# A decoder on one core: token rows fetched from another engine's queue, and the maxima of the cross attention one slot sooner

## What was changed

The fetch of a tile's token rows moves from the GpSimd queue (`pool_rows`) to the SyncE queue (`sp_rows`), at the same slot and rank, and it now waits for the table of tiles there, which `sp_weights` no longer does by itself. `pe_maxima` and `act_maxima` of a cross-attention unit begin at slot 5 of the unit and no longer at slot 6. The first three score rounds of unit 32 wait for all score maxima of unit 31, and before them the program waits for both halves of the maxima rows of unit 31.

```diff
             if g == 2 * B:
+                pe.wait_ge(maxrows_placed.sem, maxrows_placed.at(g - 1, NT))
                 pe.wait_ge(hiding_placed, 16 * 2 * NT * LANES)
             for r in range(U.n):
                 bank = score_bank(g, r)
                 if U.kind == "ctx":
                     context_banks[r % 3].take(pe)
                     context_banks[r % 3].until(max_taken.sem, max_taken.at(g, r + 1))
-                elif g == 2 * B and r < 3:
-                    context_banks[scores_ready.at(g, r) % 3].take(pe)
+                elif g and U.kind != units[g - 1].kind and r < 3:
+                    pe.wait_ge(max_taken.sem, max_taken.at(g, 0))
...
-                    (0, 0, pe_scores), (U.n + 1 + (U.kind == "ctx"), 2, pe_maxima), (U.attend, 1, pe_attend),
+                    (0, 0, pe_scores), (U.n + 1, 2, pe_maxima), (U.attend, 1, pe_attend),
...
-                    (U.n + 1 + (U.kind == "ctx"), 1, act_maxima), (U.attend, 0, act_attend), (U.outputs - 1, 1, act_outputs))
+                    (U.n + 1, 1, act_maxima), (U.attend, 0, act_attend), (U.outputs - 1, 1, act_outputs))
...
-            def pool_rows(pool, j):
+            def sp_rows(sp, j):
                 if j % HALF_TILES == 0:
                     half = j // HALF_TILES
                     for q in range(half * HB + HB - 2, half * HB + HB):
-                        pool.wait_ge(scattered.sem(q), scattered.at(q))
-                    pool.wait_ge(table_ready, half + 1)
+                        sp.wait_ge(scattered.sem(q), scattered.at(q))
+                    sp.wait_ge(table_ready, half + 1)
                     if half == 0:
-                        pool.wait_ge(tok_by_dve.sem, tok_by_dve.at(last))
+                        sp.wait_ge(tok_by_dve.sem, tok_by_dve.at(last))
                     else:
-                        pool.wait_ge(res_ready.sem, res_ready.at(last))
-                b = pool.value_load(tile_place[0:1, j:j + 1], min_val=0, max_val=HALF_BLOCKS - 1)
+                        sp.wait_ge(res_ready.sem, res_ready.at(last))
+                b = sp.value_load(tile_place[0:1, j:j + 1], min_val=0, max_val=HALF_BLOCKS - 1)
                 if j >= LANES:
-                    pool.wait_ge(rows_turned.sem, rows_turned.at(j - LANES))
-                pool.dma_start(rows_of(j)[:].rearrange("p n c -> p (n c)"),
+                    sp.wait_ge(rows_turned.sem, rows_turned.at(j - LANES))
+                sp.dma_start(rows_of(j)[:].rearrange("p n c -> p (n c)"),
                              blocks[j // HALF_TILES][bass.ds(b, 1)].rearrange("o p f -> p (o f)")).then_inc(rows_loaded.sem(j), 16)
                 yield
 
             def sp_weights(sp, j):
                 lane = j % WEIGHTS
-                if j % HALF_TILES == 0:
-                    sp.wait_ge(table_ready, j // HALF_TILES + 1)
                 e = sp.value_load(tile_expert[0:1, j:j + 1], min_val=0, max_val=E - 1)
...
             def sp_stages(sp):
-                return slots(sp, (-7, 4, sp_weights))
+                return slots(sp, (-9, 3, sp_rows), (-7, 4, sp_weights))
...
-            def pool_stages(pool):
-                return slots(pool, (-9, 3, pool_rows))
-
-            return sp_stages, pe_stages, act_stages, dve_stages, pool_stages
+            return sp_stages, pe_stages, act_stages, dve_stages, lambda pool: []
```

## What the kernel has to compute

```python
x = _layernorm(x + _L0_attn_ref(x, ...))              # causal, 16 heads of 8 channels
x = _layernorm(x + _L0_xattn_ref(x, ctx_768, mask_BxS_bk0, ...))
x = _layernorm(x + _L0_ffn_ref(x, ...))

# _L0_ffn_ref
for l in range(L):                                    # L = 2
    x = x + _attn(_ln(x, ln1_w[l], ln1_b[l]), ...)
    h = _ln(x, ln2_w[l], ln2_b[l])
    moe = _token_moe if l % 2 == 0 else _seq_moe
    x = x + moe(h, ...)
# _token_moe: top 2 of 8 experts for each token; expert e:
#   gelu(h @ w1[e] + b1[e]) @ w2[e] + b2[e], weighted and summed
```

## The kernel as it stood

| what | before |
|---|---|
| time, median of 3 runs | 1329.9 us (1321.83 to 1331.52) |
| time of the profiled execution | 1329.9 us |
| its span | 1328.2 us |
| TensorE matmul (PE) busy | 1214.7 us, 91% |
| VectorE (DVE) busy | 925.7 us, 70% |
| ScalarE (ACT) busy | 803.5 us, 60% |
| GpSimd (POOL) busy | 710.7 us, 54% |
| chain that ended last, by engine | PE 65%, DVE 12%, SyncE queue 6%, issue 5% |

### One profiled run, no edit

The page is one execution under the profiler, slowest core; times in us unless marked ns, Lnnn a source line. Parts: engine busy times, 40 slices in busy tenths (PEclk is TensorE's granted clock), DMA queues, the critical chain, the costliest instruction groups (busy, mean ns, idle before and its releaser), DMA issues.

```text
span 1328.2 us, 30592 instructions
## 1 busy us (share of the span) xinstructions
PE 1214.7 (91%) x9884; PEld 989.8 (75%) x9884; DVE 925.7 (70%) x2791; ACT 803.5 (60%) x1629; POOL 710.7 (54%) x1279
## 2 busy tenths in 40 slices
PE   2999999998887789999999899999999999989996
PEld 1777777777665567777777799898677777769896
DVE  5789999989777788888995222125788888635553
ACT  3567777766665366666666556564666666655452
POOL 4355555565331146777777531332677775445553
PEclk9899999998987789999998899999899999979998
DMA  4687777525665445554451777787565666355773
GB/s 108 183 230 230 222 224 205 130 69 150 177 168 160 119 122 130 132 133 125 130 128 57 210 225 236 240 262 216 139 156 146 149 157 147 81 156 160 218 203 102
DMA packets 208291, 216.94 MB, mean 163 GB/s; under 512 B 46403, under 2 KB 157507, under 8 KB 208132
## 3 DMA queue, kind: packets, MB, share of 16 engines
q1 hardware_dynamic: 191088, 193.49, 54.1%
q0 software_dynamic: 6304, 14.43, 3.9%
q10 hardware_dynamic: 10740, 7.06, 1.7%
HBM read 126.90 MB, written 85.46 MB: 160 GB/s over the span
## 4 chain that ended last, share of the span: by engine, by line
PE 65%; DVE 12%; SPq 6%; issue 5%; ACT 4%; DMA 3%; POOL 2%; ACTq 1%; POOLq 0%; DVEq 0%
PE scores L619 6%; PE weights L1573 6%; PE values L709 5%; PE weights L673 5%; PE scores L1831 4%; PE weights L678 4%; PE weights L1847 4%; PE values L716 3%; PE scores L1557 3%; SPq L475 3%; PE scores L628 3%; DVE negmax L1014 3%; DMA windows<-parts 2%; PE tokens L648 2%; PE tokens L582 2%
## 5 line engine op out<-in xcount | busy, mean ns | idle before, releaser
L1170 POOL TENSOR_SCALAR_AFFINE_SELECT probs<-probs 128x256 f32<-128x256 f32 (+1 forms) x576 | 279.6, 491 | 227.0 <-ACT probs L859 224.3
L859 ACT ACTIVATE probs<-weights 128x512 f32<-128x512 f32 x448 | 264.7, 598 | 121.4 <-PE weights L673 88.4
L1014 DVE TENSOR_REDUCE negmax<-scores 128x4 f32<-128x512 f32 x384 | 261.4, 686 | 84.2 <-PE scores L619 80.8
L619 PE MATMUL scores<-keys,queries 128*128 128x512 f32 (+1 forms) x384 | 185.7, 486 | 6.0 <-issue 1.6
L859 ACT ACTIVATE probs<-weights,keybias 128x512 f32<-128x512 f32 x192 | 131.4, 688 | 64.0 <-PE weights L673 47.7
L673 PE MATMUL weights<-queries,keys 104*128 104x256 f32 x768 | 159.9, 291 | 0.7 <-issue 0.3
L673 PEld LDWEIGHTS weights<-queries,keys 104*128 104x128 f32 x768 | 140.5, 195 | 22.6 <-issue 3.6
L1018 DVE TENSOR_REDUCE negmax<-scores 128x2 f32<-128x512 f32 (+1 forms) x192 | 130.9, 685 | 28.8 <-PE scores L625 19.2
L678 PEld LDWEIGHTS weights<-queries,keys 104*128 104x128 f32 x768 | 114.8, 195 | 10.2
L709 PE MATMUL values<-probs,v 128*32 128x256 f32 x1536 | 108.1, 401 | 3.4 <-POOL probs L1170 3.4
L678 PE MATMUL weights<-queries,keys 104*128 104x128 f32 x768 | 110.1, 268 | 0.0
(11 more groups left out here) (285 smaller groups left out, 2745.5 us busy)
## 6 DMA issues: line engine op xcount, KB each, us to landing
windows<-parts SPq DMA_DIRECT2D x192, 192.0 KB
queries<-windows SPq DMA_DIRECT2D x64, 384.0 KB
hidden_room<-in_m_w SPq DMA_DIRECT2D x78, 256.0 KB, 3.0
out_room<-in_m_w SPq DMA_DIRECT2D x78, 256.0 KB, 3.2
keys<-windows SPq DMA_DIRECT2D x192, 96.0 KB
routed_rows<-zeros SPq DMA_DIRECT2D x64, 256.0 KB, 3.7
windows<-parts SPq DMA_DIRECT2D x64, 120.0 KB
expert_rows<-probs ACTq DMA_DIRECT2D x46, 128.0 KB, 3.3
```

Of the source, the lines that this page charges most:

```text
L619: i = pe.matmul(bank[:], queries[0:rows, s, t * P:(t + 1) * P], keys[0:rows, s::S4, half * P:(half + 1) * P], start=True, stop=True)
L859: act.activation(probs[:, n % RING], weight_banks[n % 2][:], ACT.Exp, scale=SCALE, **bias).then_inc(exp_done.sem, 1)
L1014: i = dve.tensor_reduce(most[:, part, s, :], bank[:].rearrange("p (a k) -> p a k", k=P), AX.X, ALU.max, negate=True)
L1170: pool.affine_select(out=block, in_=block, compare_op=ALU.is_ge, fill=0.0, base=0, pattern=[[0, heads], [1, P]], channel_multiplier=-1).th ...
```

## Forecast, written ahead of the run

It took TensorE to set the pace in the expert tiles and keys through SyncE to delay cross-attention scores. 1329.9 - 2.5 (entry) - 1.0 (maxima) gave about 1326.4 us; predicted 1326.5 us, range 1317 to 1334.

## Timing with the edit

Slower: a run takes 0.65% more time than it did.

The changed kernel takes 1339.8 us (median of 21 runs, 1331.7 to 1346.6) where the kernel before takes 1330.3 us (median of 21 runs, 1321.8 to 1337.4). The ratio is 1.0065, with a 95% interval of 1.0045 to 1.0086: about 9 us slower. The profiled execution of the changed kernel took 1345.7 us (a span of 1343.9), 5.9 us above its median, while that of the kernel before lies at its median, so the stages show the places of the loss better than its exact size.

What follows compares the result with a forecast made beforehand.

Steps and rivals of the forecast that it cites:

- The row fetches cost SyncE nothing: Steady expert tiles: TensorE is busy 55.00 of 55.00 us, SyncE runs several tiles ahead, so moving the fetches brings nothing.
- A row fetch at the head of the SyncE queue holds back what is behind it: SyncE queue: fetch waits for second table and turned rows, delaying weights, keys, windows; +13 us, about 1343 us.
- The entry to the tiles gains 2.5 us: Last ffn unit's masking: removing three row fetches (1.8 us) and an issue gap (0.7 us) from GpSimd saves 2.5 us.
- Both halves of the maxima "ahead of the next unit's scores" gain 1 us: Cross attention: earlier placing takes away most of the 4.5 us wait for maxima rows, counted as 1 us gain.
- only turns into a longer wait for keys: Cross attention: where keys through SyncE set the pace (26.4 us of waits), removing the maxima wait just lengthens key waits.
- The new wait ahead of unit 32 counts 0: Before unit 32's scores: the new wait gathers waits that stood a round later, counted as 0.

## Looking back

### Why the prediction was wrong

I predicted 1326.5 us, within 1317 to 1334, by a gain of 3.5 us; the kernel got slower, 1330.3 to 1339.8 us (ratio 1.0065, 1.0045 to 1.0086). The measured outcome has two causes, each shown alone, and of about equal weight in the kernel's time, as each cost lies within the other's interval. First, the earlier maxima: with them and the new waits ahead of unit 32 alone the kernel took 1337.4 us (ratio 1.0061). TensorE now waits 13 to 14 us in the cross attention for `maxparts`, VectorE's partial maxima, ahead of work that it used to do meanwhile. These waits stand in for 12.7 us of waits for keys, so its idle time did not grow; its busy time grew from 107.8 to 119.6 us, at a mean granted clock of 0.80 where it was 0.86. Second, the row fetch on SyncE: alone it took 1335.3 us (ratio 1.0051), because the queue of SyncE then has 3.73 us of work for a tile, where it had 2.64 and TensorE finishes a tile in 3.73 us, and has nothing left for the next stage.

- **The row fetches cost SyncE nothing, which "runs several tiles ahead": this step failed.** SyncE was ahead in buffers, not in time. Its issue time was never added up: four transfers, the row fetch and two register reads of 0.76 us each come to 3.73 us a tile. The 36.0 us for which the queue stood waiting for weight buffers to come free was the slack, and the row fetch, at 1.1 us, uses 46 x 1.1 = 51 us. What the next stage then adds, such as 4.8 us to stack unit 48, goes straight into late rows (4.13 us of TensorE idle in one place). With two more register reads a tile on the queue and no transfer added or moved, the tiles took 193.7 us where the kernel before has 182.8 and the row move alone 195.0, and the kernel 1341.3 us against 1329.9; there the weights came late instead of the rows. With the rows on SyncE and the two bias transfers of a tile taken off its queue, the tiles took 185.7 us and the kernel 1327.3 us against 1329.6. The path and the landing of the rows are therefore not the cause.
- **A row fetch at the head of the SyncE queue holds back what is behind it: named as the strongest way to a slower kernel, with the wrong trigger.** I put it on the waits for the second table and for turned rows. The profile shows no such wait in the changed kernel; the queue is simply full. Rows were late (5.3 us), and the weights too: with the row move alone two tiles' products started 0.09 us after their weights landed. I had it cost the time of the keys in the cross attention, where nothing of it shows: that stage took 129.3 us with the row move alone, as before.
- **The entry to the tiles gains 2.5 us: right in kind, too large.** With the row fetches out from between the masks TensorE waits 2.6 us for masks where it waited 3.5, and 1.6 us with the row move alone. But with the earlier maxima alone, and the row fetches still on GpSimd, it waits 2.0 us, so a gain of 0.9 to 1.9 us is no more than one execution differs from another there. The stretch that holds the entry was 1.6 us shorter with the rows alone and 5.5 us shorter in the profile of the whole change; single executions differ by a few us there, so the larger number can't be laid to the entry.
- **Both halves of the maxima "ahead of the next unit's scores" gain 1 us: this step failed.** I looked at the wait that would go (4.5 us for maxima rows) and at the keys (26.4 us). Both figures count the gaps ahead of weight loads too; ahead of the products TensorE waited 12.7 us for keys, and no wait for maxima rows is listed. I looked at these, and not at what the half that moves forward waits for. In the queue before, a projection, an attend round and eight products of values stood between the unit's last scores and its maxima, about the time VectorE needs to finish `maxparts`. The move puts that wait ahead of them. The stage grew from 129.3 to 139.1 us, and to 137.2 with this part alone. With both halves of the maxima ahead of the scores but behind that work it took 127.5 us, and the kernel's time did not change (0.9997), so the order against the scores had neither the cost nor the gain that I gave it.
- **Where the keys set the pace, the gain "only turns into a longer wait for keys": failed with it.** The keys paced the stage before, by SyncE's issue. After, the keys are in time. In the kernel after, VectorE's `negmax` and TensorE's products of the maxima lead the chain of waits (12.9 and 12.3%), where SyncE's issue of keys did before (32.2%). What the prediction left out besides is TensorE's clock: the same products took 119.6 us after, at a mean granted clock of 0.80, and 107.8 us at 0.86 before. That is the whole growth of the stage, as idle time went from 21.5 to 19.5 us. With the earlier maxima alone the clock of the stage was 0.78, and in the four other runs that leave the first half in its place it was 0.87 to 0.89.
- **The new wait ahead of unit 32 counts 0: no sign against it.** From the last scores of the cross attention to the first of unit 32 it took 6.8 us before and 6.5 us after. The waits were not tried alone.

The Trainium skill, page "Perfetto Trace Analysis", section "DMA Instruction — HWDGE (DVE, Sync)", says that such an instruction's profiled time is the sequencer's and the descriptor generator's, and not the movement of the data. The trace agrees: a first-layer weight transfer shows 0.34 us in the queue and lands a median of 3.1 us after its issue. Both times matter here, and it is the first that ran out.

What stays open: the two parts alone cost 0.61% and 0.51%, together 1.1%, and the whole change costs 0.65% (0.45 to 0.86). The intervals of the parts are wide enough that the sum may be less, but something may also be given back when both are there; no run tells these apart. In the two profiles the stages account for it so: 2.0 us ahead of the cross attention, 9.8 in it, -5.8 from there to the tiles, 16.7 in them and -7.0 behind them, 15.7 us of span in all. The first and the last of these are no more than runs with the same code in that place differ by: the cross attention starts between 302.1 and 308.6 us in the seven profiles, and with both halves of the maxima together, behind the covering work, the stretch behind the tiles takes 391.1 us, 7.5 less than in the kernel before. Of the 16.7 us that the tiles lost, 10.4 are idle time of TensorE, of which the trace names 5.3 as waits for rows and 3.6 stand ahead of first-layer products, where the waits for weights stand; 6.3 are busy time, with the clock at 0.96 at the end of the stage. It also stays open why the clock fell with the earlier maxima, and whether they would cost anything at an unchanged clock: whole executions with them alone at a mean clock of 0.949 to 0.950 took 1334.8 to 1339.4 us, and those of the kernel before at 0.950 to 0.951 took 1333.7 to 1336.9 us.

### What to carry to other kernels

Before a transfer moves to another queue, add up that queue's issue time in one round of the loop, register reads included (a gap of 0.76 us with one here, and 0.55 us for each further one), and compare it with the round of the engine that sets the pace; the time that the queue now stands waiting for a free buffer is all the slack it has, and neighbours of the loop must live from it too. Before an instruction moves forward in an engine's order, ask what it waits for and which work then falls behind that wait: what stood ahead of it may have been the cover. And compare busy and idle time of a stage apart: here one wait took another's place, idle time stayed, and the stage grew by busy time at a lower clock.

### What the runs showed of the hardware

The issue of transfers and register reads took all of SyncE's time while every one of its transfers was listed at only 0.33 to 0.38 us: 5 x 0.35 = 1.7 us of 3.73 us a tile are in the listed durations, and the rest is in the gaps, above all those of the two register reads. Two more reads in a row lengthened the gap from 0.76 to 1.87 us. A queue can be full with under half of its time listed.

TensorE's clock fell to its lower level for 6 us at about 350 us of the changed kernel, behind a wait of 1.41 us, and for some 3.5 us at 345 us of the kernel before, behind a wait of 2.71 us. The same products took 11.8 us more at a mean of 0.80 than at 0.86. The times of one kernel's executions go along with it: of 31 of the kernel before, the four at a mean granted clock of 0.950 to 0.951 took 1333.7 to 1336.9 us, and the five at 0.962 to 0.965 took 1321.0 to 1329.1 us.
